# Cross attention on one core: softmax sums by ScalarE's accumulator, and the operand parts placed by DMA

### What is the reference?

```python
def proj(x, W, b):
    return (x @ W + b).reshape(B, S, HEADS, D_K).transpose(0, 2, 1, 3)
qh, kh, vh = proj(q, Wq, bq), proj(k, Wk, bk), proj(v, Wv, bv)     # q: layernorm(x); k, v: the context
scores = jnp.einsum('bhqd,bhkd->bhqk', qh, kh) / jnp.sqrt(jnp.float32(D_K))
scores = jnp.where(mask == 0, jnp.float32(-1000000000.0), scores)  # mask: (8, 1, 512), over keys
probs = jax.nn.softmax(scores, axis=-1)
ctx = jnp.einsum('bhqk,bhkd->bhqd', probs, vh)
ctx = ctx.transpose(0, 2, 1, 3).reshape(B, S, D_MODEL)
return ctx @ Wo + bo
```

### What does the change do?

The sums of the softmax are no longer made by matmuls with ones. After VectorE has the maximum of a query-major tile, ScalarE takes the exponential of that tile, in place in `p_query`, and its accumulator output gives the row sum. `p_query` has three banks in place of two, and `p_sum` is gone. The sums (16 columns of 128) are inverted, turned by TensorE, copied by ScalarE, placed in a row and spread over 128 partitions by DMA, and `divide` multiplies by them. The query and key parts are each made in one instruction over 128 partitions (before: four over 32 partitions, one for each head), and DMAs fold them into the stacks; for that, the columns of `Wq` and `Wk` are stored in another order when they are split. The scale of the scores moves from the exponential to the layer norm's factor and the query bias. The residual has two buffers in place of four, loaded tile by tile. The order of the steps in a group is new on all engines.

```diff
+        SUM_ROW = ROWS
+        BANKS = 3
...
+        RES_RING = 2
+        PLACES = 3
...
-        q_all = a.sb("q_all", [P, SEQ])
-        qs = a.sb("qs", [ROWS, SLOTS, GROUP, SEQ], F32R)
+        qk_hi = a.sb("qk_hi", [P, 2, SEQ], F32R)
+        qk_lo = a.sb("qk_lo", [P, 2, SEQ], F32R)
+        qs = a.sb("qs", [ROWS + 1, SLOTS, GROUP, SEQ], F32R)
         ks = a.sb("ks", [ROWS, SLOTS, GROUP, SEQ], F32R)
...
-        p_query = a.ps("p_query", [P, 2, SEQ])
+        p_query = a.ps("p_query", [P, BANKS, SEQ])
         p_out = a.ps("p_out", [P, SEQ])
-        p_sum = a.ps("p_sum", [P, SEQ])
         p_work = a.ps("p_work", [P, 2, SEQ])
...
-        staged = [v[:, :, :], res[:, :, :], prob[:, 0:GROUP, :], prob[:, GROUP:P_RING, :]]
+        staged = [v[:, :, :], prob[:, 0:GROUP, :], prob[:, GROUP:P_RING, :], v[:, :, :]]
...
+                def place_q(b, c):
+
+                    t, slot = GROUPS * b + c, c % SLOTS
+                    sp.wait_ge(s["q_hi"], t + 1)
+                    for block in (0, 2):
+                        sp.dma_start(qs_raw[block * HEAD:(block + 1) * HEAD, slot, :, :], qk_hi[:, 0, :].bitcast(F32)).then_inc(q_placed[slot], DMA)
+                    taken(sp, use_group(b, c, "q"))
+                    sp.dma_start(qs_raw[HEAD:2 * HEAD, slot, :, :], qk_lo[:, 0, :].bitcast(F32)).then_inc(q_placed[slot], DMA)
+
+                def place_k(b, c):
+
+                    t, slot = GROUPS * b + c, c % SLOTS
+                    sp.wait_ge(s["k_hi"], t + 1)
+                    for block in (0, 1):
+                        sp.dma_start(ks_raw[block * HEAD:(block + 1) * HEAD, slot, :, :], qk_hi[:, 1, :].bitcast(F32)).then_inc(k_placed[slot], DMA)
+                    taken(sp, use_group(b, c, "k"))
+                    sp.dma_start(ks_raw[2 * HEAD:3 * HEAD, slot, :, :], qk_lo[:, 1, :].bitcast(F32)).then_inc(k_placed[slot], DMA)
...
+                def place_sum(b, c):
+
+                    slot = c % SLOTS
+                    sp.wait_ge(s["sums_kept"], GROUPS * b + c + 1)
+                    sp.dma_start(qs_raw[SUM_ROW:SUM_ROW + 1, slot, :, :].rearrange("o h q -> o (h q)"), recips_t).then_inc(sum_placed[slot], DMA)
+
+                def spread_sum(b, c):
+
+                    t, slot = GROUPS * b + c, c % SLOTS
+                    at_least(sp, s["yl_made"], t - 1)
+                    sp.wait_ge(sum_placed[slot], DMA * stack_fills(b, c))
+                    for h in range(GROUP):
+                        row = qs_raw[SUM_ROW:SUM_ROW + 1, slot, h, :].rearrange("o (u q) -> o u q", u=1)
+                        sp.dma_start(y[h * HEAD:(h + 1) * HEAD, slot, :], row.to_broadcast([1, HEAD, SEQ])).then_inc(sum_spread[slot], DMA)
...
                 load_w(2)
+                sp.wait_ge(s["w_lo"], 1)
                 load_w(3)
                 sp.wait_ge(s["stacks_set"], 2)
                 place_bias(0, 0)
-                repeat_q(0, 0)
-                repeat_k(0, 0)
-                repeat_q(0, 1)
+                place_bias(0, 1)
+                place_q(0, 0)
+                place_k(0, 0)
+                place_q(0, 1)
...
                 def query_scores(b, c, n):
                     t, slot, qt, h = GROUPS * b + c, c % SLOTS, n // GROUP, n % GROUP
                     if n == 0:
-                        pe.wait_ge(s["q_lo"], t + 1)
-                        taken(pe, use_group(b, c, "k"))
-                        pe.wait_ge(q_twice[slot], DMA * stack_fills(b, c))
-                        pe.wait_ge(k_twice[slot], DMA * stack_fills(b, c))
-                        pe.wait_ge(bias_placed[slot], DMA * stack_fills(b, c))
+                        pe.wait_ge(q_placed[slot], PLACES * DMA * stack_fills(b, c))
+                        pe.wait_ge(k_placed[slot], PLACES * DMA * stack_fills(b, c))
+                        pe.wait_ge(bias_placed[slot], DMA * (b + 1))
                         at_least(pe, s["max_kept"], t)
-                    elif n > 1:
-                        pe.wait_ge(s["max_made"], STEPS * t + n - 1)
-                    pe.matmul(p_query[:, n % 2, :], qs[0:MAX_ROW, slot, h, qt * P:(qt + 1) * P], ks[0:MAX_ROW, slot, h, :],
+                        at_least(pe, s["row_exp"], STEPS * t)
+                        at_least(pe, s["sums_kept"], t)
+                    elif n >= BANKS:
+                        pe.wait_ge(s["row_exp"], STEPS * t + n - BANKS + 1)
+                    pe.matmul(p_query[:, n % BANKS, :], qs[0:MAX_ROW, slot, h, qt * P:(qt + 1) * P], ks[0:MAX_ROW, slot, h, :],
                               start=True, stop=True).then_inc(s["query_scores"], 1)
 
                 def turn_max(b, c):
-                    pe.wait_ge(s["max_made"], STEPS * (GROUPS * b + c + 1))
-                    pe.transpose(p_query[0:GROUP * TT, 0, 0:P], negmax[:, :, :].rearrange("p h t -> p (h t)"), ident[:, :])\
+                    t = GROUPS * b + c
+                    pe.wait_ge(s["max_made"], STEPS * (t + 1))
+                    pe.wait_ge(s["row_exp"], STEPS * t + STEPS - 2)
+                    pe.transpose(p_query[0:GROUP * TT, 1, 0:P], negmax[:, :, :].bitcast(F32).rearrange("p h t -> p (h t)"), ident[:, :])\
                         .then_inc(s["max_turned"], 1)
+
+                def turn_sums(b, c):
+                    pe.wait_ge(s["sum_recip"], GROUPS * b + c + 1)
+                    pe.transpose(p_query[0:GROUP * TT, 2, 0:P], row_recips[:, :, :].rearrange("p h t -> p (h t)"), ident[:, :])\
+                        .then_inc(s["sums_turned"], 1)
 
                 def values(b, g, kt):
 
@@ -1476,14 +1548,8 @@
                     if kt == 0:
                         at_least(pe, s["y_made"], t)
                     for h in range(GROUP):
-                        pe.matmul(p_out[h * HEAD:(h + 1) * HEAD, :], v[:, kt, g * P + h * HEAD:g * P + (h + 1) * HEAD],
-                                  prob[:, (GROUP * kt + h) % P_RING, :], start=(kt == 0), stop=(kt == TT - 1))
-
-                def sums(b, g, kt):
-
-                    for h in range(GROUP):
-                        mm = pe.matmul(p_sum[h * HEAD:(h + 1) * HEAD, :], ones[:, :], prob[:, (GROUP * kt + h) % P_RING, :],
-                                       start=(kt == 0), stop=(kt == TT - 1))
+                        mm = pe.matmul(p_out[h * HEAD:(h + 1) * HEAD, :], v[:, kt, g * P + h * HEAD:g * P + (h + 1) * HEAD],
+                                       prob[:, (GROUP * kt + h) % P_RING, :], start=(kt == 0), stop=(kt == TT - 1))
                     mm.then_inc(s["pv_done"], 1)
...
@@ -1540,52 +1606,53 @@
                         turn_max(b, g)
                         if after:
                             project(*next_, "k")
+                        turn_sums(b, g)
+                        piece(0, 0)
                         k_steps(0, 1)
-                        piece(0, 0, 1)
-                        k_steps(2, 3, 4)
+                        piece(0, 1)
+                        k_steps(2, 3)
+                        turn_next(0)
+                        k_steps(4)
                         values(b, g, 0)
                         k_steps(5)
-                        sums(b, g, 0)
-                        k_steps(6, 7)
-                        turn_next(0)
                         q_next(0)
+                        turn_next(1)
+                        k_steps(6)
+                        q_next(1)
+                        k_steps(7)
+                        q_next(2)
+                        turn_next(2)
                         k_steps(8)
+                        q_next(3)
                         values(b, g, 1)
-                        turn_next(1)
-                        q_next(1)
                         k_steps(9)
-                        sums(b, g, 1)
-                        q_next(2)
-                        k_steps(10)
-                        turn_next(2)
-                        q_next(3)
-                        k_steps(11)
                         q_next(4)
                         turn_next(3)
+                        k_steps(10)
+                        q_next(5)
+                        k_steps(11)
+                        q_next(6)
+                        turn_next(4)
                         k_steps(12)
+                        q_next(7)
                         values(b, g, 2)
-                        q_next(5)
                         k_steps(13)
-                        turn_next(4)
-                        q_next(6)
+                        q_next(8)
+                        turn_next(5)
                         k_steps(14)
-                        sums(b, g, 2)
-                        q_next(7)
+                        q_next(9)
+                        turn_next(6)
                         k_steps(15)
-                        turn_next(5, 6)
                         for k in range(KT):
-                            q_next(8 + k)
+                            q_next(10 + k)
                             if not last or g < GROUPS - 2:
                                 project(*later(b, g + 2), "q", (k,))
```

(213 more changed lines are left out.)

145 lines of the change are left out of this document (80 added, 65 removed).

### Where does the old version spend its time?

The page is one execution under the profiler, slowest core; times in us unless marked ns, Lnnn a source line. Parts: engine busy times, 40 slices in busy tenths (PEclk is TensorE's granted clock), DMA queues, the critical chain, the costliest instruction groups (busy, mean ns, idle before and its releaser), DMA issues. The chain is left out here.

```text
span 2914.7 us, 43042 instructions
## 1 busy us (share of the span) xinstructions
PE 2637.0 (90%) x15344; PEld 1747.3 (60%) x15344; DVE 1856.9 (64%) x2680; ACT 1241.3 (43%) x2216; POOL 305.1 (10%) x465
## 2 busy tenths in 40 slices
PE   7989999999999997688989989898989689999999
PEld 5666666666666664444545545454555278888887
DVE  5776667676666764566877787877777363333332
ACT  4454444444444533245555455555555232222221
POOL 1111212121111111101010000001010000000000
PEclk8999999999999998799999999999999899999999
DMA  3111111111111111311111111111111230010000
GB/s 120 30 52 41 48 45 45 44 45 44 45 45 45 45 30 37 123 44 34 55 55 62 44 51 44 51 44 47 47 47 27 78 117 29 29 33 29 32 33 19
DMA packets 62726, 140.93 MB, mean 48 GB/s; under 512 B 9352, under 2 KB 10376, under 8 KB 57480
## 3 DMA queue, kind: packets, MB, share of 16 engines
q1 hardware_dynamic: 62592, 138.97, 16.1%
HBM read 71.05 MB, written 25.17 MB: 33 GB/s over the span
## 5 line engine op out<-in xcount | busy, mean ns | idle before, releaser
L1802 DVE TENSOR_REDUCE xa_negmax<-xa_p_query 128x1 f32<-128x512 f32 x512 | 343.1, 687 | 177.0 <-PE xa_p_query L1462 171.3
L1647 ACT ACTIVATE xa_prob<-xa_p_key,xa_m_scale 128x512 f32<-128x512 f32 x512 | 335.6, 686 | 186.4 <-PE xa_p_key L1448 180.8
L904 DVE TENSOR_REDUCE sa_negmax<-sa_p_query 128x1 f32<-128x384 f32 (+3 forms) x384 | 226.7, 599 | 219.0 <-PE sa_p_query L487 218.0
L1448 PE MATMUL xa_p_key<-xa_qs,xa_ks 98*128 98x512 f32 x512 | 208.3, 438 | 51.4 <-ACT xa_prob L1647 48.5
L1462 PE MATMUL xa_p_query<-xa_ks,xa_qs 97*128 97x512 f32 x512 | 227.4, 449 | 29.2 <-DVE xa_negmax L1802 26.3
L1462 PEld LDWEIGHTS xa_p_query<-xa_ks,xa_qs 97*128 97x128 f32 x512 | 97.2, 191 | 188.0 <-DVE xa_negmax L1802 146.1
L2232 DVE SCALAR_TENSOR_TENSOR ff_h<-ff_pu,ff_silu 128x512 f32<-128x512 f32 x96 | 66.4, 691 | 210.0 <-ACT ff_silu L2154 209.7
L1448 PEld LDWEIGHTS xa_p_key<-xa_qs,xa_ks 98*128 98x128 f32 x512 | 96.1, 194 | 152.7 <-ACT xa_prob L1647 126.2
L2154 ACT ACTIVATE ff_silu<-ff_pg 128x512 f32<-128x512 f32 x96 | 57.3, 597 | 293.5 <-PE ff_pu L2104 293.5
L479 PE MATMUL sa_p_query<-sa_ks,sa_qs 96*128 96x256 f32 (+2 forms) x512 | 167.7, 371 | 5.9 <-issue 2.2
L461 PE MATMUL sa_p_key<-sa_qs,sa_ks 97*128 97x256 f32 (+2 forms) x512 | 139.0, 363 | 18.2 <-ACT sa_prob_even L759 11.3
(11 more groups left out here) (225 smaller groups left out, 5800.9 us busy)
## 6 DMA issues: line engine op xcount, KB each, us to landing
sa_rows<-in_x SPq DMA_DIRECT2D x8, 1024.0 KB, 6.7
sa_qs<-sa_qs SPq DMA_DIRECT2D x32, 256.0 KB, 2.9
sa_ks<-sa_ks SPq DMA_DIRECT2D x32, 256.0 KB, 2.9
sa_res<-in_x SPq DMA_DIRECT2D x8, 1024.0 KB, 5.4
x<-sa_res SPq DMA_DIRECT2D x32, 256.0 KB, 3.3
xa_rows<-x SPq DMA_DIRECT2D x8, 1024.0 KB, 5.6
xa_v_next<-in_ctx SPq DMA_DIRECT2D x8, 1024.0 KB, 5.4
xa_qs<-xa_qs SPq DMA_DIRECT2D x32, 256.0 KB, 2.9
```

Source lines behind the costliest of these rows:

```text
L904: dve.tensor_reduce(dst, src, AX_X, ALU.max, negate=True).then_inc(s["max_made"], 1)
L1448: pe.matmul(p_key[:, n % 2, :], ks[0:ROWS, slot, h, kt * P:(kt + 1) * P], qs[0:ROWS, slot, h, :], start=True, stop=True).then_inc(s["key_s ...
L1647: act.activation(prob[:, n % P_RING, :], p_key[:, n % 2, :], ACT.Exp, scale=m_scale[:, 0:1]).then_inc(s["exp_made"], 1)
L1802: dve.tensor_reduce(negmax[:, h, qt:qt + 1], p_query[:, n % 2, :], AX_X, ALU.max, negate=True)\
```

### What were the times without the change?

| | |
|---|---|
| median of 3 executions | 2919.59 us (2919.45 to 2926.48) |
| the profiled execution | 2916.41 us, span 2914.7 us |
| granted TensorE clock, mean | 0.969 |
| busy of the span: TensorE, VectorE, ScalarE, GpSimd | 90%, 64%, 43%, 10% |
| exponentials of the cross attention (L1647) | from 1251.2 us to 2296.5 us |

### Did it help?

Change in run time: +5.0%.

The changed kernel takes 3069.5 us (3059.1 to 3072.0) against 2920.2 us: it is slower, ratio 1.050 (95% interval 1.047 to 1.053). The forecast was 2932 us, so the direction was right and the size was not: 149 us were lost, not 12.

What follows compares the result with a forecast made beforehand. TensorE bounds the groups before, at 33.0 us; after, ScalarE's 26.4 us of work plus 6.9 of waits make 33.3. Over 32 groups that is about +10 us, plus some 3 at the start: 2932 us, range 2865 to 2995.

Steps and rivals of the forecast that it cites:

- TensorE loses 4.6 us of work a group, VectorE about 7: Per head group: ones matmuls leave TensorE, 4.6 us; six of eight low parts and the large reciprocal leave VectorE, roughly 7.
- A row exponential costs 0.8 us: On ScalarE, 16 added exponentials a group, estimated at 0.8 us each with the accumulator read, so +12.8 us.
- 26.4 us a group in the forecast: ScalarE's work a group rises from 18.0 us: -4.7 for conversions, +12.8 for exponentials, +0.3 for the second turned copy.
- ScalarE waits some 7 us a group: Around the turned maximum in each group, ScalarE cannot spread its work and waits some 7 us, 6.9 in the sum.
- The waits that were named: ScalarE's waits: key projection 2.4 us, output or value piece and first scores 2, first row maximum 1.5, query scores 1.
- So the time rises: A group takes 33.3 us against 33.0, about +10 us over 32 groups; slower by over 0.3% had chance 0.50.
- the forecast's waits: The 6.9 us a group that ScalarE was to wait, added to its 26.4 us of work.
- Full clock throughout: TensorE's clock in the head groups: the prediction gave it no term and no size.
- Some 3 us at the start: Ahead of the groups, a later weight load and a serial first group of exponentials add some 3 us.
- The DMAs cost nothing: The prediction's sum for the groups holds no term for the DMAs that place parts and sums.

### Why was the prediction right in direction and wrong in size?

**Main cause.** The added row exponentials lie on the path that all engines share. Cutting them from 512 to 64 columns, with nothing else changed, took 87 us of the 149 away (3069.5 to 2982.6 us, stage clock 0.82 to 0.88). A query-score bank is free only after score matmul, maximum and exponential; ScalarE does the row exponentials in turn with the exponentials of the key scores, each waiting for the other's inputs. It is busy only 60% of the stage (716 of 1186 us), and yet 166 us less of its work shortened the stage by 93 us, 0.56 us for each. The change put 154 us more on it; at that price, by estimate, 86 us. With more work on ScalarE the quotient is alike, 0.67 us with the key parts written by the engines in place of DMAs and 0.50 with key and query parts, though there VectorE had more work too and DMAs fell away. In the last of these kernels, with the accumulator sums, their DMAs, the moved scale and the new order left of the change, the time was 3136.5 us, so these cost 216 us and the placing by DMA repaid 67.

**Second cause, not foreseen.** TensorE's granted clock was 0.97 in the stage before and 0.82 after. It fell to 0.50, which is 1.2 GHz, behind an idle stretch of 2 us ahead of a group's first query score; with such stretches filled, it fell 4 us later behind waits for ScalarE of 1.14 and 0.42 us. At 0.50 eight value matmuls took 1.93 us in place of 1.06, and ScalarE waited 0.92 us for the next key score. This is a loop: an engine that paces TensorE also slows it, and is held up by it. Added matmuls on fixed weights, 14 in each group and some 14 more in three groups of four, brought the clock to 0.95, ScalarE's waits for key scores from 141 to 112 us and the time to 3033.8 us. So at least 36 us of the loss come from the clock; they overlap with the 87, whose run had a higher clock too. The Trainium skill, "TensorE: Matmul & The Clock Gate", Part 1, says that the default state of the gate is throttled and activity releases it; by that rule, unneeded matmuls can pay for themselves, and the trace agrees: 18 us gained by filling the waits at the first scores (hardly more than the intervals), 36 by filling the stretch where the two kinds of scores alternate too.

**Third cause.** The stage starts 14.6 us later, and 15.5 us if both kernels are counted from the first instruction of the stage's layer norm (78.1 us in place of 62.6 to the first exponential). About half of it is the moved scale: VectorE waited 6.0 us for the mask and began to scale the layer norm's rows 11.5 us behind that first instruction in place of 4.2, so 7.3 us. No run had the scale in its old place, so this is read from the two timelines alone. Making the key's and the query's high and low weights in the other column order took ScalarE 3.87 us for `Wk` (1.90 for `Wv`, which keeps its order), and VectorE sixteen instructions, 4.6 us together, in place of one of 2.3. With the key's weights in the old order and its parts written by the engines the first exponential came after 69.9 us, with both weights and both parts after 74.0; so the new order of the weights costs some of the rest, and how much is not shown.

What of the prediction held or failed, step by step:

- *TensorE loses 4.6 us of work a group, VectorE about 7.* VectorE's busy time fell by 244 us, 7.6 a group: right. TensorE's fell in count only; at the lower clock its busy time rose from 950 to 974 us.
- *A row exponential costs 0.8 us.* Too high: 0.66 to 0.68 us with the accumulator read, which no row of the kernel before had priced. The exponentials of the key scores even became cheaper (0.60 us in place of 0.69, 0.48 from start to start in the alternation), since the scale is no longer read from a tile. The Trainium skill, "ScalarE: Activation LUTs", What ACT_TABLE_LOAD costs, puts such an operand at about 93 ns; here it is 687 - 597 = 90. So ScalarE's work was 26.4 us a group in the forecast and 716.4 / 32 = 22.4 us measured.
- *ScalarE waits some 7 us a group.* This is the step that failed: 37.1 - 22.4 = 14.7 us, twice the forecast. More than half of the excess lies where the forecast had put nothing: in the stretch in which the two kinds of exponentials alternate, ScalarE waits about 4.5 us a group for key scores and maxima (means over the stage, from its timeline), and TensorE takes 14.0 us in place of 10.1 from its first query score to its last key score. The waits that were named came out at 1.9 us for the key projection (forecast 2.4), 3.7 for the results that TensorE turns and the first key scores (2), 2.4 for the first row maximum (1.5) and 2.3 behind the last pieces (1).
- *So the time rises.* The direction was luck in part: too much work (4.0 us a group) made up for too little waiting (7.8 us). With the measured work and the forecast's waits a group would take 22.4 + 6.9 = 29.3 us, and the kernel would have been faster.
- *Full clock throughout.* Assumed without saying so; it was 0.82.
- *Some 3 us at the start.* Mis-sized: 14.6 us.
- *The DMAs cost nothing.* They weren't in the sum. The share of the DMA engines rose from 0.16 to 0.59, the key parts landed after 4.9 and 6.7 us in place of 2.9, the placing of the maximum took 3.7 us in place of 1.8, and TensorE waited 82 us in the stage ahead of first scores, 21 of them without a releaser in the profile. They cost something, less than the work that would replace them: with the key parts written by ScalarE and VectorE the 52 us of waits at the first query score went to 1, and ScalarE's wait for the first maximum from 2.4 to 1.1 us a group, but the kernel got slower by 34 us, with TensorE's waits for exponentials at 141 us in place of 69. What the DMAs cost by themselves is not shown.

What stays open: how much of the remainder is the new order of the steps by itself. With the row exponentials over 64 of 512 columns 62 us are left, 14 of them at the start; no run had the new order with the row exponentials left out, nor the placing by DMA without the accumulator sums. The 87 us and the 36 us overlap and don't add up.

### What carries over to other kernels?

An engine at 43% of the span is not free to take work: ask whether its new instructions stand in a chain of handovers with two or three banks between, and price them by an experiment on a similar chain (here 0.56 us for each microsecond) and not by the idle share. Work taken off TensorE, where it was what kept it busy between handovers, can take its clock away too; look at the granted clock of the stretch before counting the saving. A wait that disappears is a gain only if its removal costs less elsewhere: doing the work of the slow DMAs on ScalarE and VectorE removed their waits and made the kernel slower by 34 us. And a factor that moves takes its inputs with it: with the scale in the layer norm, the layer norm waited 6.0 us for the mask.

### What did the runs show of the hardware?

- The accumulator read is an instruction of its own, of 0.19 to 0.24 us, but the next exponential starts about 0.09 us after it starts; a 128x512 exponential from PSUM to PSUM with the read takes 0.66 us from start to start.
- A 128x512 exponential with a scale from a tile took 687 ns, without it 597 ns.
- A 256 KB transfer from 128 partitions of 2 KB each into a stack of 32 partitions landed after 4.9 us, one from 32 partitions of 8 KB after 2.9 us. A placing of 8 KB that was issued right behind the key's three such transfers took 6.3 us (median), one issued behind the query's three 3.7 us; with both kinds of transfers replaced, both placings took 2.6 us, and in the kernel before the one of the maxima took 1.8.
- TensorE's clock kept at 1.00 through a filled wait fell to 0.50 4 us later, behind waits of 1.14 and 0.42 us for ScalarE; with one added matmul behind most scores of that stretch it stayed at 1.00 there.
